# Attention scores from two fp32r parts of q and k, with head pairs in the two row halves of the array

### Which function is being tuned?

```python
x = x + ln(L0_attn(ln(x)))   # 16 heads, LoRA on q, k, v and o, all 1024 x 1024 scores
x = x + ln(L0_ffn(ln(x)))
x = x + ln(L1_attn(ln(x)))   # 16 query heads, 4 key heads, rotary, causal, 1024 tokens
x = x + ln(L1_ffn(ln(x)))    # 8 experts with top-p weights
# inside an attention:
scores = einsum('bhqd,bhkd->bhqk', q, k) / 4
out = einsum('bhqk,bhkd->bhqd', softmax(scores), v)
```

### What does the change do?

q and k are split into two fp32r parts. Three products of parts (hi-hi, hi-lo, lo-hi) in 48 rows, and 16 rows of which two take the parts of the maximum, make 64 rows for a head, and the operands of two heads lie in the two row halves of the partitions. A unit is such a pair and half of the queries, and all units of the first half of the queries come before those of the second; a step is two heads and 128 keys. One VectorE instruction takes the maxima of both heads, over two banks; ScalarE takes the exponential of one head in one instruction. The products with v put two heads of two successive key tiles into the four column groups, 256 queries at a time, and a matmul with a folding matrix adds the two key tiles up when the output is turned. Scores, rows of maxima and turned outputs share a ring of two PSUM slots in a fixed order. The parts are stored to DRAM by SyncE already laid out by slots, and GpSimd's DMAs load the operands and write the rows of maxima. The split weights of the feed-forward stage that GpSimd makes during the first attention begin at the ninth unit. The diff, cut:

```diff
-PARTS = 3
-Q_SLOT = [0, 0, 0, 1, 1, 2]
-K_SLOT = [0, 1, 2, 0, 1, 0]
-SLOTS = len(Q_SLOT)
-KS = SLOTS * HD
-KM = KS + PARTS
+PARTS = 2
+PAIRS = HEADS // 2
+SLOTS = 3
+ROW = 64
 VW = HD + 1
 BIG = -3.0e38
 EPS = 1e-5
@@ -53,9 +51,7 @@
 I1 = 512 // P
 TOP_P = 0.9
 ARENA = 212480
-AHEAD = 3
-EARLY0, EARLY1 = 17, 30
-LEAD = 12
+LEAD = 6
...
-    qa = [sb(f"qa{i}", [P, 2, GH, HALF], BF16, C_ + 8 * K * i) for i in range(2)]
-    ka = [sb(f"ka{i}", [P, GH, T], BF16, C_ + 16 * K + 8 * K * i) for i in range(2)]
-    qa2 = sb("qa2", [P, 2, GH, HALF], BF16, C_ + 24 * K)
-    parts = [sb(f"parts{i}", [P, PARTS, T], BF16, D_ + 6 * K * i) for i in range(4)]
-    qf = sb("qf", [P, 2, HALF], F32, E_)
-    qd = sb("qd", [P, 2, HALF], F32, E_ + 4 * K)
-    rot = sb("rot", [P, 2, 2, HALF], F32, E_ + 8 * K)
-    o_t = sb("o_t", [P, 2, HALF], F32, E_)
-    attn = sb("attn", [P, NT, D], F32, E_ + 4 * K)
+    pt = sb("pt", [P, 4, 2, HALF], F32, A_ + 8 * K)
+    q0_t = sb("q0_t", [P, PAIRS, T], F32R, C_)
+    k0_t = sb("k0_t", [P, PAIRS, T], F32R, D_)
+    q1_t = sb("q1_t", [P, PAIRS, T], F32R, C_)
+    k1_t = sb("k1_t", [P, 2, T], F32R, 68 * K)
+    parts0 = [sb(f"parts0_{i}", [P, PARTS, T], F32R, at)
+              for i, at in enumerate((G_, G_ + 8 * K, H_, H_ + 8 * K))]
+    parts1 = [sb(f"parts1_{i}", [P, PARTS, T], F32R, H_ + 24 * K + 8 * K * i) for i in range(3)]
+    rot = sb("rot", [P, 2, 2, HALF], F32, D_)
+    qf = sb("qf", [P, 2, HALF], F32, 84 * K)
...
+    items0 = [(1, 0, 1, 0, 2), (0, 0, 1, 0, 1), (1, 1, 2, 0, 2), (0, 1, 2, 0, 1), (1, 2, 4, 0, 2), (0, 2, 4, 0, 1),
+              (1, 4, 8, 0, 2), (0, 4, 8, 0, 1), (0, 0, 8, 1, 2)]
+    s_st0 = [sem(f"qk0_stored{n}") for n in range(len(items0))]
+    s_in0 = [sem(f"qk0_in{n}") for n in range(len(items0))]
+    def store_rows(eng, scr, part, rows, cols, op, s_done):
+        for dst, src in (((0, 3, 2), 0), ((1, 2, 1), 1)) if op == 0 else (((0, 2, 1), 0), ((2, 3, 1), 1)):
+            n = len(range(*dst))
+            eng.dma_start(scr[rows, dst[0]:dst[1]:dst[2], cols],
+                          part[rows, src:src + 1, cols].bitcast(F32).broadcast_to([rows.stop - rows.start, n, cols.stop - cols.start]))\
+               .then_inc(s_done, 16)
+    def load_rows(eng, dst, par, c0, c1, cols, scr, s_done):
+        eng.dma_start(dst[ROW * par:ROW * par + ROW, c0:c1, cols],
+                      scr[HD * c0:HD * c1, :, cols].rearrange("(p d) s t -> (d s) p t", d=HD)).then_inc(s_done, 16)
+    def load0(pool, n):
+        op, p0, p1, h0, h1 = items0[n]
+        pool.wait_ge(s_st0[n], 64)
+        for par in range(2):
+            load_rows(pool, (q0_t, k0_t)[op], par, p0, p1, slice(HALF * h0, HALF * h1), (scr_q, scr_k)[op][par], s_in0[n])
+    LOAD0_AT = {-1: (0, 1, 2, 3), 0: (4, 5), 1: (6, 7), 3: (8,)}
+    def loads0(pool, v):
+        for n in LOAD0_AT.get(v, ()):
+            if n == 0:
+                pool.wait_ge(s_pad, 48)
+            load0(pool, n)
+    def operands0(pe, u):
+        for n, (op, p0, p1, h0, h1) in enumerate(items0):
+            if u == p0 + 8 * h0:
+                pe.wait_ge(s_in0[n], 32)
...
+        units = [(p, qh) for qh in range(2) for p in range(PAIRS)]
...
+        due = [0] * len(tiles)
+        later = NS
+        for i in reversed(range(len(tiles))):
+            due[i] = later = min(tstart[tiles[i][0]] - LEAD, later - 1)
+        ring = [(due[i], 1, "scores", i) for i in range(len(tiles))]
+        rows_at = [due[send[u] - 1] + 2 for u in range(NU)]
+        ring += [(rows_at[u], 2, "rows", u) for u in range(NU)]
+        out_at = [tstart[u + 1] + 3 for u in range(NU)]
+        ring += [(out_at[u], 0, "out", u) for u in range(NU)]
+        ring.sort()
...
+                loads(pool, -1)
+                for v in range(NU):
                     b = v % 2
+                    p, qh = units[v]
                     pool.wait_ge(s_neg, v + 1)
                     if v >= 2:
                         pool.wait_ge(s_nmT, v - 1)
-                    k = NM * v
-                    pool.tensor_copy(nmp[:, b, 0, :], nmd[:, b, :]).then_inc(s_nm, 1)
-                    pool.wait_ge(s_nm, k + 1)
-                    pool.tensor_tensor(nmf[:, b, :], nmd[:, b, :], nmp[:, b, 0, :], ALU.subtract).then_inc(s_nm, 1)
-                    pool.wait_ge(s_nm, k + 2)
-                    pool.tensor_copy(nmp[:, b, 1, :], nmf[:, b, :]).then_inc(s_nm, 1)
-                    pool.wait_ge(s_nm, k + 3)
-                    pool.tensor_tensor(nmp[:, b, 2, :], nmf[:, b, :], nmp[:, b, 1, :], ALU.subtract).then_inc(s_nm, 1)
-                    if extra_pool:
-                        extra_pool(pool, v)
+                    nm = nmd[:, b, :].rearrange("p (m q) -> p m q", m=2)
+                    pool.tensor_copy(nmp[:, b, :, 0, :], nm).then_inc(s_nm, 1)
+                    pool.wait_ge(s_nm, 2 * v + 1)
+                    pool.tensor_tensor(nmp[:, b, :, 1, :], nm, nmp[:, b, :, 0, :].bitcast(F32), ALU.subtract)\
+                        .then_inc(s_nm, 1)
+                    loads(pool, v)
+                    pool.wait_ge(s_nmE, v + 1)
+                    pool.dma_start(q_t[SLOTS:SLOTS + 97:32, p, HALF * qh:HALF * qh + HALF], nmt[:, b, :])\
+                        .then_inc(s_nmR[b], 16)
+                    extra_pool(pool, v)
...
+                def scores(n, i):
+                    u, qt, kh, w = tiles[i]
+                    p, qh = units[u]
                     if i == 0 or tiles[i - 1][0] != u:
-                        operands(pe, g, qh)
-                    if i >= s_banks(i):
-                        pe.wait_ge(s_max, i + 1 - s_banks(i))
-                    kb, kx = kop(g, hl)
+                        operands(pe, u)
+                    slot_free(n)
                     diag = causal and HALF * kh + w == P * (4 * qh + qt + 1)
-                    m = pe.matmul(PS[:, i % s_banks(i), 0:w], qbuf[g % NB][0:KS, qh, hl, P * qt:P * qt + P],
-                                  kb[0:KS, kx, HALF * kh:HALF * kh + w], start=True, stop=not diag)
+                    for par in range(2):
+                        rows = slice(ROW * par, ROW * par + ROW)
+                        m = pe.matmul(PS[:, 2 * (n % 2) + par, 0:w],
+                                      q_t[rows, p, HALF * qh + P * qt:HALF * qh + P * qt + P],
+                                      k_t[rows, keys_of(p), HALF * kh:HALF * kh + w], start=True, stop=not diag)
                     if diag:
-                        m = pe.matmul(PS[:, i % s_banks(i), w - P:w], ident_b[:], mask_b[:, 0, :], start=False, stop=True)
+                        for par in range(2):
+                            m = pe.matmul(PS[:, 2 * (n % 2) + par, w - P:w], ident_b[:], mask_b[:, 0, :],
+                                          start=False, stop=True)
                     m.then_inc(s_s, 1)
...
+                def scores_t(s):
                     u, kt, q0 = steps[s]
-                    g, qh = units[u]
-                    pe.wait_ge(s_e, 2 * s + 2)
-                    if kt == 0 and u >= 1:
-                        pe.wait_ge(s_oE, u)
-                    last = s == tstart[u + 1] - 1
-                    for hl in range(GH):
-                        w = VW * (g if k_once else GH * g + hl)
-                        m = pe.matmul(PS[32 * hl:32 * hl + 32, 6, q0:HALF], vaug[:, kt, w:w + 32],
-                                      pt[:, (2 * s + hl // 2) % 6, hl % 2, q0:HALF], start=kt == 0, stop=last)
-                    m.then_inc(s_pv, 1)
+                    p, qh = units[u]
+                    if s == tstart[u]:
+                        pe.wait_ge(s_nmR[u % 2], 16 * (u // 2 + 1))
+                    if s >= 1:
+                        pe.wait_ge(s_e, 2 * s - 1)
+                    for par in range(2):
+                        rows = slice(ROW * par, ROW * par + ROW)
+                        m = pe.matmul(PS[:, 4 + (2 * s + par) % 3, q0:HALF], k_t[rows, keys_of(p), P * kt:P * kt + P],
+                                      q_t[rows, p, HALF * qh + q0:HALF * qh + HALF], start=True,
+                                      stop=not (causal and P * kt >= HALF * qh))
+                    if causal and P * kt >= HALF * qh:
+                        for par in range(2):
+                            m = pe.matmul(PS[:, 4 + (2 * s + par) % 3, q0:q0 + P], ident_b[:], mask_b[:, 1, :],
+                                          start=False, stop=True)
+                    m.then_inc(s_T, 1)
+                def pv(g, half):
+                    u, kt, _ = steps[2 * g]
+                    p, qh = units[u]
+                    if half == 0:
+                        pe.wait_ge(s_e, 4 * g + 4)
+                        if kt == 0 and u >= 1:
+                            pe.wait_ge(s_oE, u)
+                    m = None
+                    for odd in range(2):
+                        q0 = steps[2 * g + odd][2]
+                        lo, hi = max(q0, 256 * half), 256 * half + 256
+                        for par in range(2):
```

(224 more changed lines are left out.)

270 lines of the change are left out of this document (73 added, 197 removed).

### What does the profiler show before the change?

The page is one execution under the profiler, slowest core; times in us unless marked ns, Lnnn a source line. Parts: engine busy times, 40 slices in busy tenths (PEclk is TensorE's granted clock), DMA queues, the critical chain, the costliest instruction groups (busy, mean ns, idle before and its releaser), DMA issues.

```text
span 961.7 us, 12240 instructions
## 1 busy us (share of the span) xinstructions
PE 852.2 (89%) x4392; PEld 521.8 (54%) x4392; DVE 607.0 (63%) x1082; ACT 451.8 (47%) x662; POOL 310.7 (32%) x321
## 2 busy tenths in 40 slices
PE   6788999999958999992938999985999999999995
PEld 5512222222237877772823344335788888888884
DVE  6697888888156777767757777706644444444444
ACT  3305666666846565562212564584423333333323
POOL 6001111110023635535300131113135556555632
PEclk9958999999988999996956999997899999999998
DMA  4750040500000200000074010000110110110001
GB/s 133 177 127 4 2 132 2 67 2 1 2 1 1 90 1 1 1 2 0 33 169 161 2 34 3 1 1 2 66 57 10 66 66 1 66 66 1 1 0 44
DMA packets 21420, 38.36 MB, mean 40 GB/s; under 512 B 5200, under 2 KB 15120, under 8 KB 19824
## 3 DMA queue, kind: packets, MB, share of 16 engines
q1 hardware_dynamic: 19488, 20.14, 9.2%
q0 software_dynamic: 1728, 17.37, 4.9%
q10 hardware_dynamic: 144, 0.07, 0.0%
HBM read 30.81 MB, written 6.55 MB: 39 GB/s over the span
## 4 chain that ended last, share of the span: by engine, by line
PE 67%; DVE 19%; ACT 4%; issue 4%; POOL 2%; DMA 2%; SPq 1%; ACTq 0%; DVEq 0%; POOLq 0%
PE PS L520 36%; DVE mx L925 10%; PE PS L819 9%; PE PS L789 8%; PE PS L855 7%; DVE stats L316 1%; DMA ka<-scr_k 1%; DVE f_g L1337 1%; POOL rstd L330 1%; DVE h_lo L1348 1%; PE PS L806 1%; SPq L698 1%; PE PS L420 1%; DVE parts L570 1%; ACT pt L893 1%
## 5 line engine op out<-in xcount | busy, mean ns | idle before, releaser
L925 DVE TENSOR_REDUCE mx<-PS 128x1 f32<-128x512 f32 (+1 forms) x448 | 258.7, 627 | 76.2 <-PE PS L789 54.2
L893 ACT ACTIVATE pt<-PS 128x1024 f32<-128x1024 f32 (+1 forms) x224 | 200.3, 932 | 124.2 <-PE PS L855 76.6
L789 PE MATMUL PS<-ka,qa 96*128 96x512 bf16 (+1 forms) x448 | 159.3, 405 | 26.8 <-DMA ka<-scr_k 16.5
L1791 DVE TENSOR_TENSOR m_glo<-m_g,m_ghi 128x512 fp32r<-128x512 f32 x64 | 82.5, 1290 | 127.7 <-ACT m_ghi L1771 127.7
L855 PE MATMUL PS<-qa,ka 99*128 99x512 bf16 (+1 forms) x448 | 129.0, 366 | 6.4 <-DVE mx L925 5.4
L789 PEld LDWEIGHTS PS<-ka,qa 96*128 96x128 bf16 x448 | 40.8, 103 | 171.2 <-DVE mx L925 138.6
L1807 POOL TENSOR_TENSOR m_sw<-m_s,wb 128x512 f32<-128x512 f32 x64 | 82.7, 1293 | 136.7 <-ACT m_s L1637 112.3
L1637 ACT ACTIVATE m_s<-PS 128x512 f32<-128x512 f32 x64 | 38.3, 598 | 166.2 <-PE PS L520 166.2
L819 PE MATMUL PS<-pt,vaug 128*32 128x512 f32 (+3 forms) x896 | 109.8, 562 | 0.4 <-ACT pt L893 0.4
L762 POOL CAST nmp<-nmd 128x16 bf16<-128x16 f32 x16 | 3.1, 196 | 308.5 <-DVE nmd L931 226.8
L520 PE MATMUL PS<-xhi,w_hi 128*128 128x512 f32 x256 | 100.8, 394 | 0.0
(11 more groups left out here) (242 smaller groups left out, 1412.4 us busy)
## 6 DMA issues: line engine op xcount, KB each, us to landing
stage<-in_w_f POOLq DMA_DIRECT2D x9, 1536.0 KB, 7.2
qa<-scr_q SPq DMA_DIRECT2D x96, 64.0 KB, 3.6
ka<-scr_k SPq DMA_DIRECT2D x30, 128.0 KB, 4.5
scr_q<-parts SPq DMA_DIRECT2D x4, 768.0 KB, 4.7
scr_k<-parts SPq DMA_DIRECT2D x3, 768.0 KB, 3.9
stage<-in_w_a POOLq DMA_DIRECT2D x1, 1088.0 KB, 5.3
x_res<-in_x SPq DMA_DIRECT2D x2, 512.0 KB, 4.8
wraw<-in_w_attn SPq DMA_DIRECT2D x1, 1024.0 KB, 8.0
```

What stands on the lines that cost most here:

```text
L789: m = pe.matmul(PS[:, i % s_banks(i), 0:w], qbuf[g % NB][0:KS, qh, hl, P * qt:P * qt + P], kb[0:KS, kx, HALF * kh:HALF * kh + w], start=Tr ...
L893: act.activation(pt[:, pair % 6, :, q0:HALF], PS[:, 2 + 2 * pr:4 + 2 * pr, q0:HALF], ACT.Exp, scale=0.25).then_inc(s_e, 1)
L925: dve.tensor_reduce(mx[:, u % 2, 4 * hl + qt, kh:kh + 1], PS[:, i % s_banks(i), 0:w], AX.X, ALU.max)\
L1791: dve.tensor_tensor(m_glo[:, k % 3, :], m_g[:, k % 2, :], m_ghi[:, k % 3, :].bitcast(F32), ALU.subtract)\
```

### What were the times without the change?

| | |
|---|---|
| median of 3 runs | 963.96 us (963.59 to 964.18) |
| span of the profiled execution | 961.7 us |
| PE busy | 852.2 us (89%) |
| DVE busy | 607.0 us (63%) |
| ACT busy | 451.8 us (47%) |
| POOL busy | 310.7 us (32%) |
| chain that ended last, by engine | PE 67%, DVE 19%, ACT 4%, issue 4% |
| chain, lines of the attentions | L925 10%, L819 9%, L789 8%, L855 7% |

### What was expected?

The prediction took TensorE and VectorE to hold the first attention at once, with TensorE, VectorE and ScalarE close together after the change. Sum: 963.96 - 13 - 12 - 8 - 2 + 5 = 934 us, range 885 to 985 us.

### What happened to the run time?

Slower: a run takes 8.0% more time than it did.

The changed kernel takes 1041.13 us (1035.41 to 1047.16) against 964.07 us: 1.0798 times as long, interval 1.0743 to 1.0854. Its executions differ among themselves more than those of before; the longer ones show a lower mean TensorE clock (0.877 and 0.879 against 0.888 and 0.886). The profiled one took 1046.35 us.

A forecast was written before the change was run, and what follows sets the result against it.

The forecast's parts named there:

- No gain: Second attention's causal body: masks force further tile changes, so the change saves nothing there.
- The row DMAs cost about 5 us: Rows of maxima sent by GpSimd's DMAs, which a short unit may have to await: about 5 us more.
- 1.42 us a step, 13 us less: First attention: a two-head step takes 1.42 us with waits, against 1.52, over 128 steps: 13 us less.
- the estimates of 1.2 and 0.6: First attention's step: a VectorE maximum of 1,024 columns about 1.2 us, a ScalarE exponential of 512 about 0.6 us.
- The 0.5 us in it for two changes of tiling: First attention's step on TensorE: two changes between row and column tiles cost some 0.5 us.
- the 1.37 us estimated for TensorE: First attention: TensorE's time per two-head step, 0.22 + 0.22 + 0.43 us plus some 0.5 us for tile changes.
- 12 us less ahead of the first exponential: First attention's start: 13 double maxima, about 16 us, replace 32 + 14 maxima of 27.7 us: 12 us less.
- 8 us less: Second attention's start: the same shortening ahead of the first exponential, about 8 us less.
- 2 us: Splitting into two parts instead of three saves 2 us.
- The other side that was named: Row halves don't run at the same time: 0.45 us more TensorE a step, kernel about 995 us; slower given 0.24.

### Why the prediction of 934 us was wrong

**The main cause.** The changed kernel's second attention ran some 130 us, from 495 to 625 us, at the lower of TensorE's two clocks. The clock fell as TensorE began to wait, 8.1 us for the first operands and then 5.6 us for the first row of maxima; from 524 us on TensorE worked almost without a gap, and the clock stayed at 0.50 for a further 100 us, until the 512-column steps of the second half of the queries had come. With 112 useless matmuls put into those two waits, and nothing else changed, the clock was 1.00 in these 100 us and the kernel took 1006.3 us instead of 1041.1. That is 34.8 of the 77 us. The kernel before has half-clock stretches at the same place (0.53 to 0.66 between 480 and 520 us), but was back at 1.00 by 530 us:

```profile
530.00:540.00 10.00, 9.74 (x71) 3.86 (x72) 7.11 (x15) 6.67 (x8) 4.16 (x6) 1.00 0.01 2
```

On this the Trainium skill, "TensorE: Matmul & The Clock Gate", Part 1, says that the throttled clock is the default and activity releases it, and that waits for DMAs bring the throttle back. The trace agrees on the waits; but it has 80.00 busy us of 80 at 0.50, so the busy share in the profile did not tell whether the clock would rise. The half arrays alone are not what kept it down: in the first attention row-half products of full width, with products in column groups between them and no masks, brought it back to 1.00 within 8 us of a wait of 11.3 us. What the second attention has besides, narrow products and masks with their changes of tiling, is what remains; which of these it was stays open. Taking the two halves of the queries in turn, so that wide steps come early, gave 1013 to 1062 us, which does not settle it.

**"No gain" in the second attention's body** was therefore the step that failed by most: it weighed the masks but had no term for the clock, and the second attention went from 156.6 to 226.1 us.

**"The row DMAs cost about 5 us."** The mechanism was named and mis-sized. TensorE waited 26.2 us for three of them in the first attention alone. An 8 KB row was issued behind operand loads of up to 1 MB and took 10 to 15 us to come through. Sending it by SyncE's queue helped little (22.3 us of waits left); issuing it ahead of the loads, in the same queue, did (3.6 us left), and took the kernel with the extra matmuls from 1006.3 to 987.0 us. So what a row waits for are transfers already given to the DMA engines, from either queue; how these share the engines no run shows.

**"1.42 us a step, 13 us less."** The parts were right: the two row halves work at the same time (a pair of 512-column score products takes 0.24 us behind another pair), two fp32r parts cost no more than three bf16 parts, a maximum takes 1.224 us and an exponential 0.598 us against the estimates of 1.2 and 0.6. A regular step is even 1.25 us. The 0.5 us in it for two changes of tiling had no row behind it and was too high: a pair of score products takes 0.44 us behind products in column groups and 0.24 us behind another pair, and the whole step is 0.12 us under the 1.37 us estimated for TensorE. The step that failed is that a unit's end was left out: some 2 us for every two heads, so that a unit takes 12.1 us, 1.51 us a step, as before. About half of it is the folding of two key tiles by plain fp32 matmuls, 1.03 us of the chain for two heads, where in the kernel before four transposes took 0.44 us of it for four heads:

```profile
595.28 0.44 PE PS L806 x4
```

With the folding in fp32r as well, on top of the extra matmuls and of the rows ahead of the loads, its four matmuls took 0.60 us instead of 1.08 (by the timelines) and the kernel 11.2 us less.

**"12 us less ahead of the first exponential."** It came at 69.3 us instead of 75.9, 6.6 us earlier; the first row of maxima was 10.7 us under way, which no term had at this place. The "8 us less" at the start of the second attention did come, by its first exponential: 238.1 us behind the end of the first attention, where it was 247.4 (the "2 us" for splitting into two parts, which no run isolates, may be in that).

**What is left.** 34.8 + 19.3 + 11.2 us leave 11.8 us over the kernel before, with all three costs taken away as far as was tried. The first attention took 213.7 us then (43.66 to 257.36), 12.1 less than before, so the change did gain there; the second still took 180.0 us (477.41 to 657.41) against 156.6. The masks bear on it, by the traces alone: a pair of mask products between row-half products takes 0.22 us in the chain at full clock,

```profile
550.24 0.43 PE PS L728 x2
550.67 0.22 PE PS L733 x2
550.89 0.56 PE PS L790 x6
```

(the run with the extra matmuls; L728 are scores, L733 masks, L790 products with v), where before a single one, L858, took 0.06 us:

```profile
578.03 0.22 PE PS L855
578.24 0.06 PE PS L858
```

With 128 such pairs that is an estimated 128 x (0.22 - 0.12) = 13 us. No run isolates it, and the other 10 us of the second attention stay open. The kernel before was not given the extra matmuls, so what they would gain there is not known. The Trainium skill, "TensorEngine Tiling (Array Packing)", Key Properties, says that a change of tiling mode drains TensorE. The trace agrees: the same pair of row-half products is 0.24 us behind another such pair and 0.43 us behind masks or products in column groups.

The other side that was named, row halves that don't run at the same time, was not what happened, though its time of 995 us lies nearer to the result than the forecast.

### What carries over to other kernels?

Sum up the steady step and then look for what comes once per unit: when units get half as large, their ends count twice. A transfer that the bound engine waits for has to be issued ahead of bulk loads, not only on another queue. After a wait, look at the granted clock and not at the busy share: if the next stage is made of narrow products and masks, idle time of some us at its start can cost tens of us behind it, as 8.1 and 5.6 us did here.

### What did the runs show of the hardware that was not expected?

TensorE had no gap for 80 us and kept clock 0.50; the same instructions in the same order kept 1.00 once they had started with it (678 against 414 matmuls in 80 us). Row-half products of full width without masks did bring the clock back from 0.50, within 8 us. An 8 KB transfer took 10 to 15 us beside 1 MB loads, in a window at 328 GB/s, on the loads' own queue, and still 8.5 to 9.6 us on another.
